# Token numbers in the slot comparison, four table banks and counts run down on PE, in the routing stage of a graph and expert layer

### What is the reference?

```python
logits = xf @ gate_w.T                       # 16384 x 64
scores = jax.nn.sigmoid(logits)
top_scores, top_idx = jax.lax.top_k(scores, 2)
flat_e = top_idx.reshape(-1)                 # 32768 pairs (token, expert)
oh = one_hot(flat_e, 64)
pos = take_along_axis(cumsum(oh, axis=0), flat_e[:, None], axis=1)[:, 0] - 1
buf = zeros((64, 512, 256)).at[flat_e, pos].set(x_pairs, mode="drop")
...                                          # experts on buf, y
valid = (pos < 512)[:, None]
y_pairs = where(valid, y[flat_e, minimum(pos, 511)], 0.0)
```

### Which lines change?

The counts go down instead of up: `left` is 1023 less the position, kept in fp16. PE makes it alone, with nine matmuls a group from the one-hots and the last row of the group before (`count_down`), so `mask` and `seen` are gone. The comparison on DVE writes the token's number within 2,048 tokens in place of a one, in the same instruction, and the one-hots go into the table matmul as they are, side by side with zeros (`picks`), so `tagged` is gone. Because fp16 holds whole numbers only up to 2,048, eight runs of 16 tiles go to the two halves of four PSUM banks. These are copied, compared with zero and joined at the end with 32 small matmuls. The copies into `rec_all` move from ACT to POOL. PE's routing loop is written out. The constants get ten more `affine_select` on POOL.

```diff
+def run_stages_flat(step, depth, pairs):
+
+    for n in range(2 * pairs + depth - 1):
+        groups = [n - d for d in range(depth)]
+        step(*[(g // 2, g % 2) if 0 <= g < 2 * pairs else None for g in groups])
...
+        picks = sb2("picks", [P, (2 * K2 + 1) * E], FP16)
+        onehot = [picks[q][:, E:].rearrange("p (t k z e) -> p t k z e", t=G, k=TOPK, z=2)[:, :, :, 0, :]
+                  for q in range(2)]
+        left = sb2("left", [P, G, E], FP16)
+        token_no_now = sb2("token_no_now", [P, G], F32)
         pos_junk = sb("pos_junk", [P, K2, E], F32)
         posdot = sb("posdot", [P, K2, E], F32)
-        at_pos = [work_a[q][:, 0:2048].bitcast(BF16).rearrange("p (k s) -> p k s", k=K2) for q in range(2)]
+        at_pos = [work_a[q][:, 0:2048].bitcast(FP16).rearrange("p (k s) -> p k s", k=K2) for q in range(2)]
...
+        psTab = [bank[2], bank[7], bank[3], bank[4]]
+        psJ = bank[5]
...
+                def join_weights():
+
+                    for half in range(2):
+                        pool.wait_ge(s_const, CONSTS + (NT + 1) * half)
+                        pool.affine_select(out=join[:], in_=join[:], compare_op=ALU.not_equal, fill=1.0,
+                                           base=-half * E, pattern=[[-1, E]], channel_multiplier=1)\
+                            .then_inc(s_const, 1)
+                        for k in range(NT):
+                            pool.affine_select(out=join_base[:, k], in_=join_base[:, k], compare_op=ALU.not_equal,
+                                               fill=float((2 * k + half) * SUPER * P), base=-half * E,
+                                               pattern=[[-1, E]], channel_multiplier=1).then_inc(s_const, 1)
 
                 def step(z, a, bb, c):
                     if c:
                         i, q = c
                         pool.wait_ge(prefix_copied[q], i + 1)
+                        wait_reuse(pool, at_done[q], i, K2)
+                        pool.tensor_copy(token_no_now[q][:], token_no[:, 2 * i + q, :]).then_inc(posdot_done[q], 1)
                         pool.wait_ge(onehot_done[q], i + 1)
                         wait_before(pool, pos_done, c, K2)
                         pool.tensor_tensor(
-                            posdot[:].rearrange("p (t k) e -> p t k e", k=TOPK), onehot[q][:],
-                            prefix[q][:].rearrange("p (t e) -> p t e", t=G).unsqueeze(2)
-                            .to_broadcast([P, G, TOPK, E]), ALU.mult).then_inc(posdot_done[q], 1)
+                            posdot[:].rearrange("p (t k) e -> p t k e", k=TOPK), onehot[q],
+                            left[q][:].unsqueeze(2).to_broadcast([P, G, TOPK, E]), ALU.mult)\
+                            .then_inc(posdot_done[q], 1)
                     if z:
                         i, q = z
                         pool.wait_ge(mv_done[q], 2 * G * (i + 1))
@@ -506,32 +533,16 @@
                         pool.wait_ge(norm_step[q], 4 * i + 3)
                         pool.tensor_tensor(norm[q][:, 1, :], neg_mean[q][:], norm[q][:, 0, :], ALU.mult)\
                             .then_inc(norm_step[q], 1)
-                    if bb:
-                        i, q = bb
-                        oh = onehot[q][:].rearrange("p t k e -> p (t k) e")
-                        pool.wait_ge(onehot_done[q], i + 1)
-                        wait_reuse(pool, prefix_done[q], i, 1)
-                        pool.tensor_tensor(mask[q][:], onehot[q][:, :, 0, :], onehot[q][:, :, 1, :], ALU.add)\
-                            .then_inc(mask_done[q], 1)
-                        pool.wait_ge(mask_done[q], i + 1)
-                        for t in range(1, G):
-                            pool.tensor_tensor(seen[q][:, t, :], seen[q][:, t - 1, :], mask[q][:, t - 1, :],
-                                               ALU.add).then_inc(seen_done[q], 1)
-                            pool.wait_ge(seen_done[q], G * i + t)
-
-                        wait_before(pool, prefix_done, bb, 1)
-                        pool.tensor_tensor(seen[1 - q][:, 0, :], seen[q][:, G - 1, :], mask[q][:, G - 1, :],
-                                           ALU.add).then_inc(seen_done[q], 1)
-                        wait_reuse(pool, table_done[q], i, 1)
-                        pass_waits(pool, passed["pool"])
-                        pool.tensor_scalar(tagged[q][:, :, 0, :], oh, part_iota[:, 0:1], 1.0, ALU.mult, ALU.mult)\
-                            .then_inc(tagged_done[q], 1)
-                        group = 2 * i + q
-                        pool.tensor_tensor(
-                            tagged[q][:, :, 1, :].rearrange("p (t k) e -> p t k e", k=TOPK), onehot[q][:],
-                            tile_iota[:, bass.ds(group * G, G)].unsqueeze(2).unsqueeze(3)
-                            .to_broadcast([P, G, TOPK, E]), ALU.mult).then_inc(tagged_done[q], 1)
-                        pool.wait_ge(seen_done[q], G * (i + 1))
+                        if isinstance(i, int) and 2 * i + q == 1:
+                            join_weights()
+                    if c:
+                        i, q = c
+                        pool.wait_ge(pos_done[q], K2 * (i + 1))
+                        for at, part in ((0, top8), (K2, idx8)):
+                            pool.tensor_copy(
+                                rec_all[:, 2 * i + q, at:at + K2].rearrange("p (t k) -> p t k", k=TOPK),
+                                part[q][:, :, 0:TOPK]).then_inc(rec_saved[q], 1)
+                        pool.tensor_copy(rec_all[:, 2 * i + q, 2 * K2:REC], rec[q][:]).then_inc(rec_saved[q], 1)
...
                         act.wait_ge(prefix_done[q], i + 1)
-                        wait_reuse(act, posdot_done[q], i, 1)
-                        act.activation(prefix[q][:], psP[:, 0:G * E], ACT.Copy).then_inc(prefix_copied[q], 1)
+                        wait_reuse(act, posdot_done[q], i, 2)
+                        act.activation(left[q][:].rearrange("p t e -> p (t e)"), psP[:, 0:G * E], ACT.Relu)\
+                            .then_inc(prefix_copied[q], 1)
...
                             act.activation(pos_junk[:, k], posdot[:, k, :], ACT.Copy,
                                            accum_out=rec[q][:, k:k + 1])\
                                 .then_inc(pos_done[q], 1)
 
-                        act.wait_ge(idx_done[q], 2 * G * (i + 1))
-                        act.wait_ge(pos_done[q], K2 * (i + 1))
-                        for at, part in ((0, top8), (K2, idx8)):
-                            act.activation(
-                                rec_all[:, 2 * i + q, at:at + K2].rearrange("p (t k) -> p t k", k=TOPK),
-                                part[q][:, :, 0:TOPK], ACT.Copy).then_inc(rec_saved[q], 1)
-                        act.activation(rec_all[:, 2 * i + q, 2 * K2:REC], rec[q][:], ACT.Copy)\
-                            .then_inc(rec_saved[q], 1)
                     if z:
...
                 run_stages(act, step, 4, NG // 2)
-                act.wait_ge(s_table, 1)
-                wait_before(act, at_done, (NG // 2, 0), K2)
-                act.activation(table, psTab[:], ACT.Copy).then_inc(s_tabc, 1)
+                for k in range(NT):
+                    act.wait_ge(s_table, k + 1)
+                    act.activation(tab_token[:, k], psTab[k][:], ACT.Copy).then_inc(s_tabc, 1)
...
                             dve.wait_ge(pos_done[q], K2 * i + k + 1)
-                            dve.tensor_scalar(at_pos[q][:, k, :], slot_iota[:],
-                                              rec[q][:, k:k + 1], None, ALU.is_equal)\
+                            t = k // TOPK
+                            dve.tensor_scalar(at_pos[q][:, k, :], left_iota[:], rec[q][:, k:k + 1],
+                                              token_no_now[q][:, t:t + 1], ALU.is_equal, ALU.mult)\
                                 .then_inc(at_done[q], 1)
...
-                        wait_reuse(dve, tagged_done[q], i, 2)
-                        dve.tensor_tensor(onehot[q][:],
+                        wait_reuse(dve, table_done[q], i, 1)
+                        wait_reuse(dve, posdot_done[q], i, 2)
+                        dve.tensor_tensor(onehot[q],
...
+                dve.wait_ge(s_const, CONSTS)
                 run_stages(dve, step, 4, NG // 2)
+                for k in range(NT):
+                    dve.wait_ge(s_tabc, k + 1)
+                    dve.tensor_scalar(tab_filled[:, k], tab_token[:, k], 0.0, None, ALU.is_gt).then_inc(s_tabf, 1)
 
                 dve.wait_ge(s_join, 1)
-                dve.tensor_copy(token_of[:].rearrange("p e s -> p s e"),
-                                psW[0][:, 0:S * E].rearrange("p (s e) -> p s e", s=S)).then_inc(tokens_done, 1)
+                dve.tensor_scalar(token_of[:].rearrange("p e s -> p s e"),
+                                  psJ[:, 0:S * E].rearrange("p (s e) -> p s e", s=S),
+                                  1.0, 0.0, ALU.subtract, ALU.max).then_inc(tokens_done, 1)
 
 
...
```

(129 more changed lines are left out.)

### Where does the old version spend its time?

One profiled execution on the slowest core, in us unless ns is written; L12 is line 12 of the kernel. 1 busy time (PEld: TensorE's weight loads), 2 busy tenths in 40 slices (PEclk: granted clock), 3 DMA queues, 4 the chain that ended last, 5 costly groups with the idle time before them and its releaser, 6 DMA issues.

```text
span 952.3 us, 20068 instructions
## 1 busy us (share of the span) xinstructions
PE 849.5 (89%) x4809; PEld 687.0 (72%) x4809; DVE 763.5 (80%) x1900; ACT 609.4 (64%) x1734; POOL 702.9 (74%) x917
## 2 busy tenths in 40 slices
PE   5877878786499999899999989899999989999984
PEld 4555555553388998798988878688787868778763
DVE  4899999998477877677778767598988877898866
ACT  5788999896467767577767766455555444554533
POOL 4899999997677777677777673477777677777674
PEclk9899999999699999999999999999999999999998
DMA  6676767574378888878888876989999989999985
GB/s 196 207 245 211 253 212 253 211 253 143 86 231 273 281 289 259 278 250 273 281 284 275 271 250 217 310 251 304 300 303 325 296 268 302 316 300 307 292 251 162
DMA packets 156085, 244.49 MB, mean 257 GB/s; under 512 B 16096, under 2 KB 123040, under 8 KB 156064
## 3 DMA queue, kind: packets, MB, share of 16 engines
q1 hardware_dynamic: 131488, 177.11, 54.6%
q0 software_dynamic: 24576, 67.14, 24.6%
HBM read 160.30 MB, written 83.89 MB: 256 GB/s over the span
## 4 chain that ended last, share of the span: by engine, by line
PE 34%; POOL 31%; issue 18%; ACT 8%; DMA 6%; DVE 3%; POOLq 1%; ACTq 0%; SPq 0%; DVEq 0%
PE bank L273 25%; POOL work_a L564 20%; PE bank L992 6%; ACT pos_junk L598 3%; POOL posdot L491 3%; POOL xn L548 2%; ACT xn L617 2%; DMA work_a<-slot_rows,slot_now 2%; DMA xn<-xn_rows,token_now 2%; POOL seen L518 1%; POOL norm L504 1%; POOL mask L514 1%; POOL tagged L530 1%; PE bank L956 1%; PE bank L948 1%
## 5 line engine op out<-in xcount | busy, mean ns | idle before, releaser
L564 POOL DMA_INDIRECT work_a<-slot_rows,slot_now x256 | 251.0, 980 | 108.1 <-issue 85.6
L548 POOL DMA_INDIRECT xn<-xn_rows,token_now x248 | 236.0, 952 | 92.8 <-issue 88.0
L715 ACT ACTIVATE work_a<-work_a,neigh,tok_now 128x256 f32<-128x256 f32 x128 | 66.5, 590 | 92.4 <-DMA work_a<-slot_rows,slot_now 91.6
L760 DVE TENSOR_SCALAR work_a<-slot_iota,rec 128x512 bf16<-128x512 f16 x256 | 103.1, 463 | 13.3 <-ACT pos_junk L598 13.3
L273 PE MATMUL bank<-xT_hi,w_hi 128*128 128x512 f32 x256 | 107.5, 420 | 0.6 <-issue 0.6
L836 DVE TENSOR_TENSOR bank<-work_b,bank 128x512 f32<-128x512 f32 x64 | 44.5, 696 | 77.0 <-PE bank L273 77.0
L273 PE MATMUL bank<-xT_hi,sw_hi 128*128 128x512 f32 x256 | 101.3, 396 | 2.8 <-DVE xT_lo L866 2.8
L273 PE MATMUL bank<-xT_hi,w_lo 128*128 128x512 f32 x256 | 101.4, 396 | 0.0
L273 PE MATMUL bank<-xT_lo,sw_hi 128*128 128x512 f32 x256 | 100.5, 392 | 0.0
L273 PE MATMUL bank<-xT_lo,w_hi 128*128 128x512 f32 x256 | 100.3, 392 | 0.0
L273 PE MATMUL bank<-xT_hi,sw_lo 128*128 128x512 f32 x256 | 100.3, 392 | 0.0
(11 more groups left out here) (123 smaller groups left out, 2363.3 us busy)
## 6 DMA issues: line engine op xcount, KB each, us to landing
slot_rows<-x_in SPq DMA_DIRECT2D x64, 512.0 KB
work_a<-in_L_ffn_w_dram SPq DMA_DIRECT2D x192, 128.0 KB, 3.2
x_in<-in_x_dram SPq DMA_DIRECT2D x32, 512.0 KB, 3.9
xn_rows<-xn SPq DMA_DIRECT2D x32, 512.0 KB, 4.6
xn_columns<-work_b SPq DMA_DIRECT2D x32, 512.0 KB, 5.3
xn<-xn_columns SPq DMA_DIRECT2D x32, 512.0 KB, 5.6
work_a<-xn_rows SPq DMA_DIRECT2D x32, 512.0 KB, 7.8
res<-in_x_dram SPq DMA_DIRECT2D x32, 512.0 KB, 7.0
```

The costliest lines, as they stand in the source:

```text
L548: pool.indirect_dma_start(out=rows[q][:, s, :], out_offset=None, in_=xn_dram, in_offset=bass.IndirectOffsetOnAxis(ap=now[:, s:s + 1], axis ...
L564: pool.indirect_dma_start(out=pair_rows[q][:, k, :], out_offset=None, in_=y_dram, in_offset=bass.IndirectOffsetOnAxis(ap=slot_now[q][:, k: ...
L715: act.activation(pair_rows[q][:, TOPK * t, :], pair_rows[q][:, TOPK * t, :], ACT.Identity, bias=neigh[q][:, t:t + 1], scale=tok_now[q][:, ...
L760: dve.tensor_scalar(at_pos[q][:, k, :], slot_iota[:], rec[q][:, k:k + 1], None, ALU.is_equal)\
```

### How fast was the old version?

| | before |
|---|---|
| median of three runs | 955.85 us |
| the profiled execution | 954.0 us, span 952.3 us |
| busy in the span: PE, DVE, ACT, POOL | 849.5, 763.5, 609.4, 702.9 us |
| busy in 120 to 160 us of the span (routing) | PE 31.94, DVE 38.58, ACT 35.97, POOL 37.65 us |
| `mask` on POOL, once a group | 761 ns |
| three copies into `rec_all` on ACT, once a group | 209, 199 and 198 ns |
| `posdot` on POOL, once a group | 1157 ns |
| last table matmul: the chain of waits from there to the first gather | PE 0.23, ACT 0.61, PE 0.33, DVE 0.62 us, from 240.66 to 242.54 us |

### What happened to the run time?

The kernel now needs 0.52% less time.

The changed kernel takes 951.07 us against 956.44 us for the kernel before (medians of 20 runs each, taken together). The ratio is 0.9948 with a 95% interval of 0.9926 to 0.997: faster by half a per cent. The profiled execution took 952.5 us, span 950.8 us.

A forecast was written before the change was run, and what follows sets the result against it. DVE was taken to bound routing, with POOL just behind. From 955.85 us, 7 to 18 us saved over 31 groups, against about 2 us at the start and 1 us at the table's end, gave 945 us, range 931 to 957 us.

The forecast's parts named there:

- The bound: In routing, DVE is the nearest bound, busy 38.58 of 40 us; only its waits and collisions with POOL can go.
- The size of the gain per group: Routing groups would fall from 6.79 us to between 6.2 and 6.55 us, saving 7 to 18 us over 31 groups.
- The term that was short: Seven comparisons per group on DVE would go from 0.40 back to 0.35 us each, saving another 0.35 us.
- The costs at both ends: About 2 us of `affine_select` at the start and about 1 us more at the table's end, against the gain.
- The step that failed: PE's seven more matmuls add about 0.5 us a group and should fit its 20% idle; the loop's code is not mentioned.
- The other side: Second operation makes each of 256 DVE comparisons 0.1 us longer, costing 26 us, ending near 970 us; chance of slower 0.14.

### Why was the prediction wrong: a gain of 20 us in the groups, and a written-out loop that was given no price?

The prediction gave 945 us, 10.9 us less than the 955.85 us it was shown; measured were 5.4 us less, by the medians of 951.07 and 956.44 us. That 951.07 us still lies in the range of 931 to 957 us is luck in part: the gain in the groups was set too low, and a loss was left out.

**The bound.** The prediction said that DVE bounds routing and that only its waits and its collisions with POOL can go. That was right. DVE is busy 39.95 of 40 us after the change, its wait of 0.23 us before the first comparison is gone, and seven comparisons take 2.35 us in place of 2.81 us. With two additions of 0.76 us each put back on POOL beside them they took 3.04 us. The Trainium skill says, on the page "SBUF — State Buffer", section "SBUF: two separate sides", that some DVE operations and those of GpSimd hold one pair of ports in turn, so that one blocks the other. The runs agree in direction, 2.35 against 3.04 us: the two comparisons that ran beside the additions took 0.76 us each, the others 0.40 us.

**The size of the gain per group** was set too low. The prediction had 6.2 to 6.55 us a group, 7 to 18 us in all; an undisturbed group takes 6.10 us against 6.79 us. With PE's loop rolled up, the time from the first `posdot` to the last fell from 212.6 to 188.3 us, a gain of 24.3 us over 31 steps, since the first steps, of up to 8.07 us before, became shorter too; in the trace of before the granted clock stood at half from 22.0 to 32.2 us, so some 1.5 us of this need not belong to the change (the kernel before with the written-out loop, at full clock from 24.8 us, took 13.9 us for its first two steps in place of 15.5 us). The term that was short is the comparisons: 0.35 us each was taken as the best that they could reach, so 0.35 us less for seven, and they take 0.46 us less; the low end of 7 us assumed that they would not speed up at all.

**The costs at both ends** were set at 3 us and measured about 4.7 us. The first `posdot` starts 2.8 us later than before (26.55 against 23.79 us). From the last `posdot` to the first gather it takes 9.2 us where it took 7.2 us. About 1.1 us of that lie behind the last table matmul (4.0 against 2.9 us), where the last bank has its copy, its comparison and its small matmuls still ahead, as predicted; the rest lies before it, where the last eight comparisons take 2.67 us in place of 2.19 us and the table matmuls behind them run in part at half clock.

**The step that failed** is the sum's silence on PE's loop being written out. The sum gave PE about 0.5 us more per group for seven more matmuls and found that this should fit. The size was right (0.67 us of `count_down` up to the next matmul, where two matmuls took 0.23 us). But it gave the longer code no price. That is the main cause of the small result: it cost some 17 us of the gain. With the loop rolled up and the rest of the change kept (all groups in one bank, so without the run of tiles in the token numbers, and with later gathers from fewer rows) the kernel took 933.71 us, ratio 0.9757 (0.9658 to 0.9856) to the kernel before; as it is, it takes 951.07 us and its ratio is 0.9948. The kernel before with the written-out loop alone took 969.16 us, ratio 1.011 (1.0018 to 1.0203). The way to the first gather shows the same: 243.6 us before, 224.0 us with the rolled loop, 234.4 and 243.8 us in two traces with the written-out one. So some 20 us were won up to the first gather, and 10 and 20 us of them were given back in those two traces; some 4 us of the 20 are owed to slow matmuls at the start of that trace, before its first code load of 16 KB.

**How the loop takes the time.** The code queue carries 16 packets of 16 KB in place of 8, one about every 20 us of routing. A transfer of a group's rows (512 KB) arrives in 16 parts, and in the traces one of the 16 often lands late around such a load, by up to 2.7 us. In the kernel before with the written-out loop alone, the six loads of `x_in` that came late from 40 us on are the six in whose course a code load started; with the loop rolled up there was no 16 KB code load between 51 and 204 us and no such lateness. That the two share a DMA engine is not shown. The store of the transposed rows must leave its buffer before ACT can fill it again; at 6.10 us a group it lands only 0.4 us before that, against about 1.1 us before. The 1.1 us was too little as well: in the kernel before with the loop written out ACT waited 8.5 us in all. In the changed kernel ACT waited up to 2.74 us, PE stood idle for 3.11 us, and its granted clock fell from 2.4 to 1.2 GHz for 6.8 us, in which 16 matmuls took 3.68 us instead of 2.00 us. The Trainium skill says, on the page "Runtime: NRT & Kernel Launch", section "Instruction fetch mechanics", that an engine streams its code in blocks of 16 KiB over a DMA queue of its own, and that the cost of a block is "mostly hidden". The packets of 16,384 bytes agree with the first; the second does not hold here, where the store beside it has 0.4 to 1.1 us of slack.

**The other side.** The prediction's strongest danger was that the second operation makes each comparison 0.1 us longer, for 26 us in all. Its direction was right, and its size 0.06 us. In the last group, where POOL did not hold up the comparisons of either kernel, eight in a row took 2.19 us before and 2.67 us after:

```profile
238.02 2.19 DVE L760 TENSOR_SCALAR work_a<-slot_iota,rec 128x512 bf16<-128x512 f16 x8 [2.49 <-ACT pos_junk L598]
```

```profile
226.86 2.67 DVE L765 TENSOR_SCALAR work_a<-left_iota,rec,token_no_now 128x512 f16<-128x512 f16 x8 [2.08 <-ACT pos_junk L610]
```

Their starts lie 0.26 us apart before and 0.32 us after. The first comparison of a group, which the prediction took to be alone but which has POOL's `norm` beside it in both kernels, went from 0.35 to 0.41 us. In the middle of routing this is hidden: before, POOL's `mask` and `seen` held the comparisons up to starts of 0.38 to 0.68 us, and without them seven take 2.35 us in place of 2.81 us. By these numbers the new form gives back an estimated 0.4 us a group of what the freed POOL wins. Which part of the form costs it (the second operation, its operand or the output type) was not tested.

**What stays open.** The two traces of the changed kernel differ by 9.4 us at the first gather and by 9.4 us the other way behind it. Why the later stages vary by that much between runs was not pursued. A table in four banks with a short loop, and a third buffer for the transposed rows, were not tried; so it is not shown that the wait for this store is the only way in which a late part costs time.

### What carries over to other kernels?

Count a written-out loop as DMA traffic: look at the code queue, and at how many microseconds lie between a transfer's landing and the moment its buffer is wanted. When a loop gets faster, that slack shrinks with it (here from 1.1 to 0.4 us). Parts that came about 2 us late stalled ACT, and behind it PE and DVE, at either slack; with 2.1 us they cost waits of 3.6 us in all. Time the unrolling by itself, apart from the change that asked for it. And work taken off GpSimd can be worth more on DVE than its own waits show, where the two work side by side; but price the new form of an instruction too, from a stretch where nothing runs beside it.

### What did the runs show of the hardware that was not expected?

- Around a code load of 16 KB, which itself took 0.9 to 2.3 us, one of the 16 parts of a transfer landed up to 2.7 us late, and sometimes one in the next group too (parts late by 2.3 and 1.4 us in two groups in a row around the load at 94.7 us of the changed kernel's second trace).
- A pause of 3.11 us on PE, after two stretches of 8 us with 7.30 us busy in each, was followed by 6.8 us at half its clock.
- A comparison of 128x512 with one operation started 0.26 us after the one before it, with two operations and fp16 out 0.32 us, where GpSimd did not hold it up; beside a GpSimd addition of 128x256 one such comparison took 0.76 us.
- 1.5 us of extra work per group on GpSimd made a group 0.65 us longer but did not change the median total (951.67 against 951.07 us); the slower loop left the stores 2.1 us of slack, and ACT waited 3.6 us for them where it had waited 6.5 and 10.9 us in two traces without the extra work.
